# Four-layer graph stack: last three turns reordered, last graph's layers 2 and 3 in other buffers

**Profile.** The page is one execution under the profiler, slowest core; times in us unless marked ns, Lnnn a source line. Parts: engine busy times, 40 slices in busy tenths (PEclk is TensorE's granted clock), DMA queues, the critical chain, the costliest instruction groups (busy, mean ns, idle before and its releaser), DMA issues.

```text
span 974.9 us, 20824 instructions
## 1 busy us (share of the span) xinstructions
PE 950.5 (98%) x7123; PEld 909.0 (93%) x7123; DVE 785.5 (81%) x2969; ACT 686.2 (70%) x1410; POOL 682.4 (70%) x717
## 2 busy tenths in 40 slices
PE   9899999999999999999999999999999999999985
PEld 8789999999999999999999999999999999999885
DVE  4557788888888888888888888888888888888764
ACT  3456677777777777777777777777777777777632
POOL 2556777877777787777777877677787777777642
PEclk9799999999999999999999999999999999999999
DMA  8112122222222222133232211222222122220200
GB/s 254 39 49 61 55 71 61 61 45 55 71 66 71 71 50 66 34 71 70 68 72 61 60 46 54 71 66 72 72 49 59 41 71 68 59 50 22 45 11 23
DMA packets 72410, 59.99 MB, mean 62 GB/s; under 512 B 15600, under 2 KB 71920, under 8 KB 72304
## 3 DMA queue, kind: packets, MB, share of 16 engines
q1 hardware_dynamic: 72304, 58.65, 22.4%
HBM read 50.21 MB, written 8.42 MB: 60 GB/s over the span
## 4 chain that ended last, share of the span: by engine, by line
PE 91%; DVE 4%; SPq 1%; ACT 1%; issue 1%; POOL 1%; DMA 1%; POOLq 0%; DVEq 0%; ACTq 0%
PE ps L1087 45%; PE ps L1094 23%; PE ps L1076 14%; PE ps L1193 3%; PE ps L1186 2%; PE ps L1181 2%; SPq L263 1%; PE ps L1282 1%; PE ps L1220 1%; PE ps L1100 1%; DMA b_bc<-in_b 1%; DVE sm L764 0%; PE ps L1136 0%; ACT RA L467 0%; ACT X L472 0%
## 5 line engine op out<-in xcount | busy, mean ns | idle before, releaser
L357 POOL TENSOR_TENSOR sm<-sm,minus_half 128x2 f32<-128x2 f32 x128 | 100.5, 785 | 107.3 <-DVE sm L775 105.8
L1087 PE MATMUL ps<-Y,RB 128*128 128x258 f32 x768 | 111.7, 289 | 4.3 <-DVE Y L779 3.7
L472 ACT ACTIVATE X<-Z,sm 128x256 f32<-128x256 f32 x190 | 103.7, 597 | 17.0 <-DVE Z L1016 10.5
L1087 PEld LDWEIGHTS ps<-Y,RB 128*128 128x128 f32 x768 | 99.2, 192 | 5.3 <-DVE Y L779 4.2
L764 DVE BATCH_NORM_STATS2 sm<-Z 128x6 f32<-128x256 f32 x256 | 95.7, 416 | 2.3
L353 POOL TENSOR_TENSOR RB<-E,RB 128x512 fp32r<-128x512 f32 x64 | 82.6, 1291 | 6.2 <-ACT RB L467 5.8
L1076 PE MATMUL ps<-wk_hi,RA 128*128 128x512 f32 x256 | 85.7, 396 | 0.2 <-DVE Y L779 0.2
L353 POOL TENSOR_TENSOR RL<-R,RH 128x1024 fp32r<-128x1024 f32 (+1 forms) x32 | 75.6, 2363 | 2.3 <-ACT RH L467 2.3
L467 ACT ACTIVATE Y<-ps 128x512 fp32r<-128x512 f32 x96 | 57.5, 599 | 26.7 <-DVE K L905 25.1
L353 POOL TENSOR_TENSOR RB<-U,RB 128x512 fp32r<-128x512 f32 x32 | 41.6, 1300 | 49.3 <-ACT RB L467 49.3
L467 ACT ACTIVATE RA<-ps 128x512 fp32r<-128x512 f32 x64 | 38.3, 598 | 51.0 <-PE ps L1193 51.0
(11 more groups left out here) (201 smaller groups left out, 3277.8 us busy)
## 6 DMA issues: line engine op xcount, KB each, us to landing
A<-in_adjT SPq DMA_DIRECT2D x96, 256.0 KB, 3.4
xT<-in_xT SPq DMA_DIRECT2D x32, 256.0 KB, 2.8
x<-in_x SPq DMA_DIRECT2D x32, 256.0 KB, 3.1
out_x<-O SPq DMA_DIRECT2D x32, 256.0 KB, 2.2
w_bc<-deg_rows SPq DMA_DIRECT2D x32, 128.0 KB, 4.4
st_w<-in_W2T SPq DMA_DIRECT2D x1, 512.0 KB, 5.8
st_w<-in_W1T SPq DMA_DIRECT2D x1, 512.0 KB, 5.7
deg_rows<-sm SPq DMA_DIRECT2D x32, 1.0 KB
```

The lines of the kernel that those rows point to most:

```text
L357: pool.tensor_tensor(rstd(l, g), veps(l, g), minus_half[:, :], ALU.pow).then_inc(s["rs" + l], 1)
L472: last = act.activation(dst[:, t, :], src[:, t, :], ACT.Identity, bias=nbias(l, g)[:, t:t + 1], scale=rstd(l, g)[:, t:t + 1])
L1087: pe.matmul(out, lhs(i, k, a), rhs(i, k, b), start=(i % per_bank == 0 and k == 0 and m == 0), stop=False)
```

**Timings so far.**

| what | value |
|---|---|
| median of three runs | 976.24 us (974.69 to 977.57) |
| the profiled execution | 976.65 us, span 974.9 us |
| mean granted TensorE clock | 0.992 of full speed |
| busy share of the span | TensorE 98%, VectorE 81%, ScalarE 70%, GpSimd 70% |
| last first product of layer 2 (graph 31) starts | 930.79 us |
| VectorE's half of the last hidden ReLU (L802) starts | 939.77 us |
| last second product of layer 2 ends | 953.87 us |
| last layer 3 projection starts | 960.29 us |
| last aggregation ends | 966.97 us |

**Computes.**

```python
def _layernorm(x, axis=-1, eps=1e-05): ...
# layer 0: attention weighted by adj
weight = adj * jnp.exp(jnp.einsum('bqd,bkd->bqk', query, keyt))
weight = weight / jnp.sum(weight, axis=2, keepdims=True)
out0 = jnp.einsum('bqk,bkd->bqd', weight, value)
# layer 1: three powers of a transition matrix
alpha = A * jnp.exp(leaky_relu(sj + si + ab)); transition = alpha / sum(alpha)
H = sum over k of (Xk @ Wk[k] + bk[k]), Xk = transition @ Xk;  out1 = relu(H)
# layer 2: two hypergraph convolutions, a layer norm over 512 hidden features between them
h = jax.nn.relu(hypergraph_conv(x, adj, W1, b1))
h = layer_norm(h, gamma, beta)
out2 = hypergraph_conv(h, adj, W2, b2) + x
# layer 3: own and aggregated features
agg = jnp.einsum('bij,bjf->bif', adj, x) / jnp.maximum(deg, EPS)
out3 = relu(jnp.concatenate([x, agg], axis=2) @ W.T)
# x = _layernorm(x + out) after each layer
```

**Change tried.** Turns 0 to 32 keep their order. Turns 33, 34 and 35 (and 36 on ScalarE and GpSimd) get lists of their own on GpSimd, ScalarE, VectorE and TensorE. For the last graph (`at() == B`) the hidden activations go to `ps[0]` instead of `ps[2]`, the sum and the sum of squares over the hidden features are made by one-column products on TensorE into `ps[1]`, and layer 3 uses `ps[1]`, `X1`, `R1` and `Z0`. The first product of layer 2 is split into `uT` (high terms) and `uT_low`.

```diff
+        def layer3(last):
+            return (ps[1], X1, R1[:, 0:NT, :], Z0) if last else (ps[3], X3, R3, Z3)
+        def hidden(last, c):
+            return bank(0 if last else 2, c // 2)[:, c % 2]
+        last_sums = ps[1][:, 0, 0:2 * NT].rearrange("p (t c) -> p t c", c=2)
...
 # GpSimd, turns 34 and 35
+                elif k == B + 2:
+                    run(aT_lo, 4); run(r_lo, 3); run(rs2, 3); run(yf_lo, 3); run(rs4, 5); run(rs3, 3)
+                else:
+                    run(aT_lo, 4); run(rs4, 5)
...
 # ScalarE
-                act.activation(bank(2, 1), R2[:, 2:4, :], ACT.Square).then_inc(s["sq"], 1)
+                act.activation(E0[:, :, :] if at() == B else bank(2, 1), R2[:, 2:4, :], ACT.Square).then_inc(s["sq"], 1)
...
             def x3(g, at, loaded):
-                freed(act, s["z4"], at(1))
-                normalise(X3, Z2, "3", "x3", g, at)
+                if at() < B:
+                    freed(act, s["z4"], at(1))
+                normalise(layer3(at() == B)[1], Z2, "3", "x3", g, at)
...
+                elif k == B + 2:
+                    run(r, 3); run(r_hi, 3); run(sq, 3); run(x3, 4); run(x3T_hi, 4); run(yf_hi, 3)
+                    run(outp, 5); run(yb_hi, 4); run(ya_sb, 4); run(x3, 3)
+                elif k == B + 3:
+                    run(x3T_hi, 4); run(aT_hi, 4); run(yb_hi, 4); run(ya_sb, 4); run(outp, 5)
...
 # VectorE
             def yf(g, at, loaded):
                 dve.wait_ge(s["rs2"], at())
+                if at() == B:
+                    dve.wait_ge(s["y_ps"], at())
...
+                elif k == B + 1:
+                    run(u, 2); run(z3, 3); run(stats3, 3); run(other_hidden, 2); run(z4, 4)
+                    run(other_hidden_lo, 2); run(hstat, 2); run(x2b, 2); run(yf, 2)
+                    run(x3T_lo, 3); run(stats4, 4)
+                elif k == B + 2:
+                    run(z3, 3); run(stats3, 3); run(other_x3, 3); run(yb_lo, 4); run(x3T_lo, 3)
+                    run(z4, 4); run(yb_lo, 3); run(stats4, 4)
+                else:
+                    run(z4, 4); run(stats4, 4)
...
 # TensorE
             def h(g, at, loaded):
...
                 pe.wait_ge(s["u_hi"], at())
-                freed(pe, s["z3"], at(1))
+                if at() == B:
+                    pe.wait_ge(s["dinv"], at())
+                else:
+                    freed(pe, s["z3"], at(1))
...
+            def column_sums(c, parts):
+                for i in range(NT):
+                    for k in range(HT_):
+                        last = pe.matmul(last_sums[:, i, c:c + 1], parts[k // 2][:, k % 2, tl(i)], ones[:, 0:1],
+                                         start=(k == 0), stop=(k == HT_ - 1))
+                return last
+
+            def y_last(g, at, loaded):
...
+                pe.wait_ge(s["r"], at())
+                pe.wait_ge(other, OTHER["r"])
+                column_sums(0, (R2[:, 0:2, :], R2[:, 2:4, :]))
+                pe.wait_ge(s["r_hi"], at())
+                pe.wait_ge(s["z3"], at(1))
+                high_terms(weighted(2), lhs, rhs, HT_, "lhs", per_bank=1)
+                pe.wait_ge(s["sq"], at())
+                column_sums(1, (S2, E0)).then_inc(s["ss_ps"], 1)
+                pe.wait_ge(s["r_lo"], at())
+                pe.wait_ge(other, OTHER["r_lo"])
+                low_terms(weighted(2), lhs, rhs, HT_, "lhs", per_bank=1).then_inc(s["y_ps"], 1)
...
+                elif k == B + 1:
+                    run(uT, 2); run(ag, 4); run(uT_low, 2); run(u2, 3); run(h, 2)
+                    busy(bank(1, 1)[:, 0], 8)
+                    run(y_last, 2); run(x3T, 3)
+                elif k == B + 2:
+                    busy(bank(1, 1)[:, 0], 12)
+                    run(u2, 3); run(yab, 4)
+                    busy(bank(1, 1)[:, 0], 10)
+                    run(x3T, 3); run(ag, 4)
+                else:
+                    run(yab, 4)
+                    busy(bank(0, 1)[:, 0], 8)
+                    run(ag, 4)
```

More of the change, by code:

```diff
@@ L441, in tick @@
             def tick(run, k):
[L442 to L460, removed]
+                if k < B + 2:
+                    run(xT_lo, 0)
+                    run(rs4, 5)
+                    run(aT_lo, 4)
+                    run(w1_lo_step, 2)
+                    run(rs0, 1)
+                    run(r_lo, 3)
+                    run(rs1, 2)
+                    run(rs2, 3)
+                    run(x2_lo, 2)
+                    run(yf_lo, 3)
+                    run(xb, 0)
+                    if k == 1:
+                        later_weights()
+                    run(u_lo, 2)
+                    run(T, 1)
+                    run(rs3, 3)
+                    run(pT, 0)
+                    run(T_lo, 1)
+                    run(pT_lo, 0)
+                elif k == B + 2:
+                    run(aT_lo, 4)
+                    run(r_lo, 3)
+                    run(rs2, 3)
+                    run(yf_lo, 3)
+                    run(rs4, 5)
+                    run(rs3, 3)
+                else:
+                    run(aT_lo, 4)
+                    run(rs4, 5)
             walk(B, tick, 6)
@@ L590, in r @@
                 for k in range(HT_ // 2 if at() == B else HT_):
-                    last = act.activation(R2[:, k, :], bank(2, k // 2)[:, k % 2], ACT.Relu, bias=b1_col[:, k:k + 1])
+                    last = act.activation(R2[:, k, :], hidden(at() == B, k), ACT.Relu, bias=b1_col[:, k:k + 1])
                 last.then_inc(s["r"], 1)
@@ L644, in tick @@
[L644 to L672, removed]
+                if k < B:
+                    run(xT_hi, 0)
+                    run(x3T_hi, 4)
+                    run(HTb_step, 1)
+                    run(r, 3)
+                    run(w1_hi_step, 2)
+                    run(sq, 3)
+                    run(r_hi, 3)
+                    run(G_hi_step, 1)
+                    run(outp, 5)
+                    run(x1, 1)
+                    if k == 1:
+                        layer3_high()
+                    run(x1T_hi, 1)
+                    run(ya_sb, 4)
+                    run(yb_hi, 4)
+                    run(x2, 2)
+                    run(x2_hi, 2)
+                    if k == 0:
+                        act.wait_ge(p_done, 2)
+                    run(v_hi_step, 0)
+                    run(yf_hi, 3)
+                    run(zs, 1)
+                    run(y2_hi, 1)
+                    if k == 0:
+                        act.wait_ge(p_done, 4)
+                    run(t_hi, 0)
+                    run(u_hi, 2)
+                    run(e1, 1)
+                    run(aT_hi, 3)
+                    run(eT, 0)
+                    if k == 0:
+                        layer1_high()
+                    run(T_hi, 1)
+                    run(y1_sb, 1)
+                    run(x3, 3)
+                    run(pT_hi, 0)
+                    if k == 0:
+                        layer2_high()
+                elif k == B:
+                    run(xT_hi, 0)
+                    run(x3T_hi, 4)
+                    run(HTb_step, 1)
+                    run(r, 3)
+                    run(w1_hi_step, 2)
+                    run(sq, 3)
+                    run(r_hi, 3)
+                    run(G_hi_step, 1)
+                    run(outp, 5)
+                    run(x1, 1)
+                    run(x1T_hi, 1)
+                    run(ya_sb, 4)
+                    run(yb_hi, 4)
+                    run(x2, 2)
+                    run(x2_hi, 2)
+                    run(yf_hi, 3)
+                    run(zs, 1)
+                    run(y2_hi, 1)
+                    run(u_hi, 2)
+                    run(e1, 1)
+                    run(aT_hi, 3)
+                    run(T_hi, 1)
+                    run(y1_sb, 1)
+                    run(x3, 3)
+                elif k == B + 1:
+                    run(x3T_hi, 4)
+                    run(r, 3)
+                    run(w1_hi_step, 2)
+                    run(sq, 3)
+                    run(r_hi, 3)
+                    run(outp, 5)
+                    run(ya_sb, 4)
+                    run(yb_hi, 4)
+                    run(x2, 2)
+                    run(x2_hi, 2)
+                    run(yf_hi, 3)
+                    run(u_hi, 2)
+                    run(aT_hi, 3)
+                elif k == B + 2:
+                    run(r, 3)
+                    run(r_hi, 3)
+                    run(sq, 3)
+                    run(x3, 4)
+                    run(x3T_hi, 4)
+                    run(yf_hi, 3)
+                    run(outp, 5)
+                    run(yb_hi, 4)
+                    run(ya_sb, 4)
+                    run(x3, 3)
+                elif k == B + 3:
+                    run(x3T_hi, 4)
+                    run(aT_hi, 4)
+                    run(yb_hi, 4)
+                    run(ya_sb, 4)
+                    run(outp, 5)
+                else:
+                    run(outp, 5)
@@ L801, in other_hidden @@
                     for k in range(HT_ // 2, HT_):
```

(192 more changed lines are left out.)

118 lines of the change are left out of this document (15 added, 103 removed).

**Effect.** The kernel needs nearly the same time, 0.21% less.

| | kernel before | kernel after |
|---|---|---|
| median, 20 runs each | 976.1 us (974.17 to 980.85) | 973.89 us (971.24 to 979.0) |
| ratio to before, 95% interval | 1 | 0.9979 (0.997 to 0.9989) |
| profiled execution, its span | 976.65 us, 974.9 us | 972.41 us, 970.6 us |
| last column-sum products of graph 30 start (L1282, then L1419) | 925.06 us | 922.70 us |
| tail: from there to the end of the span | 49.84 us | 47.90 us |

The kernel became 0.2% faster, by 2.2 us between the medians. The two spans differ by 4.3 us, but 2.36 us of that lie ahead of the tail, in turns whose order the change keeps: the graphs before it ended earlier in this execution. So traces are compared by their tails (970.6 - 922.70 = 47.90 us), measured from the last 128x1 products of graph 30. The tail is 1.94 us shorter, which agrees with the medians.

A forecast was written before the change was run, and what follows sets the result against it. The last graph's dependency chain, from about 925 us on, was taken to set the end. A nearly level start, 4.0 us gained in the middle and a level end gave 976.2 to 972.2 us; predicted 972.3 us, range 970.0 to 975.2 us.

The forecast's parts named there:

- nearly level start: Start of the last graph's turn: TensorE starts 1.3 us later, about cancelled by two buffers; hidden product near 935.4 against 934.99 us.
- the middle: Hidden product to YF of the last graph: ReLU and high part go first; YF near 946.2 instead of 950.17, 4.0 us gained.
- level end: After YF: up to 0.8 us gained in layer 3 is taken back by graph 30's aggregation; final 7.9 us stay.
- buffers of layer 3: Last graph's layer 3 no longer waits for graph 30's total: up to 0.8 us, taken back by graph 30's aggregation (1.6 us).
- buffer of the hidden product: Start of the last turn: hidden product need not wait for graph 30's Z, about cancelling TensorE's 1.3 us later start.
- way to no gain: TensorE at low clock through hidden product, sums and second weights: some 4 us of products double, ending at 976.5 us.
- The sums: Last graph's column sums on TensorE: 16 short matmul instructions each where 4 took 0.50 us, estimated 1.4 to 2.0 us per set.
- The moments: Between the last graph's second sums and YF: moments and pow take 1.6 us, so YF comes near 946.2 us.

**Why the kernel got 2 us faster and not 4.**

The forecast was a time of 972.3 us (4.0 us less), from a later but nearly level start, 4.0 us gained in the middle, and a level end. The median is 973.89 us against 976.1: inside the stated range, in the direction forecast and by the mechanism forecast, but by half the size. The gain of 0.21% falls in the class "within 0.3%", to which the forecast gave 0.25, and not in "faster by over 0.3%" with 0.68.

The place of the miss is read in the tail, the time from graph 30's last column sums to the end of the span. It shrank from 49.84 to 47.90 us, by 1.94 us. Its milestones are the hidden product (first weights of graph 31, the last graph) and YF, VectorE's write of the tile that graph 31's last hypergraph product reads. YF was forecast 21.1 us into the tail and came at 23.34 us, against 25.11 us before: 1.77 us gained and not 4.0. Of the 2.2 us that are missing the start has 1.05 us and the middle 1.15 us.

**Main cause of the gain: the order in the middle.** The forecast said that ReLU, high parts and second weights of the last graph gain by not standing behind graph 30's normalisation, transposition and projection. With that order alone put back the kernel took 978.66 us and its tail 53.84 us, 5.9 us more than with the change and 4.0 us more than before. About 1.6 us of the 5.9 are a low clock that fell on graph 30's projection in that trace. Nothing else in the change gains as much; without the order the other parts lose. In the kernel after itself the stretch from hidden product to YF took 11.95 us against 15.18 us before: 3.23 us gained, where the forecast had 4.4 us, less 0.4 us lost at the start.

**The buffers of layer 3: right in size, and a condition of the rest.** The forecast gave up to 0.8 us for them, taken back by graph 30's aggregation ahead of the last projection. In the traces the last transposition gained 2.44 us since the tail's start, the projection behind it 1.85 us and the last aggregation 1.90 us, where YF had gained 1.77 us: 0.67 us came and 0.59 us went again, and the end was level, as forecast. But with layer 3 in its old buffers under the new order the kernel took 978.67 us, with a tail of 51.93 us: the buffers are what lets graph 30's layer 3 be put off at all.

**The start: a term that was left out, about 1 us.** The forecast had the first product wait for graph 30's YF and start 1.3 us later, about 0.9 us won back by the other buffer of the hidden product, and so the hidden product 0.4 us later (10.3 us into the tail). The wait was as said (1.47 us later) and so was the buffer. What the sum took as unchanged was the length of the stretch at the low clock. The forecast named a longer one only as its way to no gain, and gave it nothing in the sum. Behind 3.96 us of idle time the 24 products ahead of graph 30's second hypergraph product took 5.28 us, behind 2.49 us in the kernel before 4.31 us: 0.97 us more, and the hidden product started 11.39 us into the tail, 1.46 us later than before. The low level of 1.2 GHz lasted through the first product, the aggregation and the low terms. With 32 filler products in the gap the clock stayed at 1.00, the 24 products took 2.93 us, the tail fell to 45.46 us and the median to 970.51 us (ratio 0.9938, interval 0.9923 to 0.9953, against 0.9979, 0.997 to 0.9989). With the aggregation first, as before the change, the traced tail was 45.55 us, yet the median only 972.92 us, with a scatter of 6.7 us. So the new start gave back 2.35 us in this trace, and no part of putting the first product first showed a gain.

The loss is not fixed. In four traces that share this start graph 30's second product began 9.74 us into the tail (the kernel after), 9.50 us (layer 3 in its old buffers), 8.85 us (the middle order put back) and 8.68 us (the sums on VectorE). The Trainium skill, page "TensorE: Matmul & The Clock Gate", section "What's actually happening", says of a kernel's start that the number of matmuls run cold varies from run to run, as the activity monitor runs free of the kernel. Here, in the middle of a kernel, the spread of 1.06 us over one trace each of four kernels agrees with that.

**The buffer of the hidden product** was forecast to about cancel what the late start costs. In the kernel before it shared a PSUM area with graph 30 and waited until 934.99 us for VectorE to have read that area into Z; the high part of its own operand was there at 933.92 us. In the kernel after it started at 934.09 us, right behind that high part. The first line is the kernel before, the second the kernel after:

```profile
933.29 0.63 ACT L467 ACTIVATE RB<-U 128x512 fp32r<-128x512 f32 x1 [3.27 <-DVE U L952]
933.41 0.63 ACT L486 ACTIVATE RB<-U 128x512 fp32r<-128x512 f32 x1 [5.73 <-DVE U L1032]
```

From the end of the high part to the hidden product it was 1.07 us before and 0.05 us after, so the traces show about 1.0 us saved. With the clock held the hidden product started 8.99 us into the tail, 0.94 us earlier than before. No run put this buffer back alone.

**The middle: 1.15 us short, in three small pieces.** From the hidden product's start to the sums it was 4.16 us, where 3.9 were forecast. From the start of the first sums to the end of the last it was 5.63 us (938.25 to 943.88), where 5.3 were forecast. From there to YF (946.04 us) it was 2.16 us, where 1.6 were forecast.

**The sums: the price held, the choice was not weighed.** The forecast priced each set of one-column products, with which TensorE sums the hidden features, at 1.4 to 2.0 us. They took 1.78 us (938.25 to 940.03) and 1.70 us (942.05 to 943.75), inside that. What it did not ask is whether VectorE would have been cheaper. VectorE's ReLU to YF took 8.81 us, and 7.96 us with the sums on VectorE; at a held clock that made the tail 0.88 us shorter (44.58 against 45.46 us). So moving the sums to TensorE was no gain in the traces. Whether it costs anything in the median stays open (971.63 us over four runs against 970.51 us over four).

**The moments,** the means and variances between sums and YF, were the largest of the three pieces. One part is a GpSimd subtraction of two numbers a row. GpSimd's timeline of the kernel after has it for graphs 30 and 31:

```profile
925.14 0.20 POOL L431 TENSOR_TENSOR sm<-eps_col,sm 128x2 f32<-128x2 f32 x1 [1.19 <-DVE sm L1050]
...
944.66 0.57 POOL L431 TENSOR_TENSOR sm<-eps_col,sm 128x2 f32<-128x2 f32 x1 [4.05 <-DVE sm L1050]
```

The long one runs beside VectorE's X2b, which the new order puts there:

```profile
944.50 0.68 DVE L1025 SCALAR_TENSOR_TENSOR X2b<-X,b_bc 128x512 f32<-128x512 f32 x1
```

X2b reads two SBUF tiles. In the kernel before the subtraction of graph 31 ran beside a VectorE instruction that reads one tile from SBUF and one from PSUM, begun 0.16 us ahead of it as here, and took 0.20 us:

```profile
949.01 0.68 DVE L779 TENSOR_TENSOR Y<-ps,Y 128x512 fp32r<-128x512 f32 x1
949.17 0.20 POOL L423 TENSOR_TENSOR sm<-eps_col,sm 128x2 f32<-128x2 f32 x1 [4.15 <-DVE sm L969]
```

In all seven traces with X2b in the new place it took 0.57 or 0.58 us. The Trainium skill, page "SBUF — State Buffer", section "Who interferes with whom", says that a VectorE instruction with two SBUF inputs contends with a GpSimd instruction that reads SBUF. The traces agree, with 0.57 against 0.20 us; no run moved X2b alone, so the cause of these 0.37 us is well supported but not shown by an experiment.

**The forecast's way to no gain** was the low clock lasting through hidden product, sums and second weights. It lasted longer than before, but the clock was full again before the hidden product. The 976.5 us given for that case are not its own sum, as 4 us on top of 972.2 make 976.2.

**What to carry to other kernels.**

In the drain of a software pipeline the last item's chain should stand ahead of the work of earlier items on every engine, and spare buffers of stages that are done are what makes that possible: here taking away the order made the tail 5.9 us longer and taking away the buffers 4.0 us, both more than the whole gain. Then look at every gap that the new order leaves on TensorE and price the clock behind it: the same 24 products took 5.28 us behind a gap of 3.96 us, 4.31 us behind one of 2.49 us and 2.93 us with the gap filled. Fillers in it brought more again than the whole change had (ratio 0.9938 against 0.9979). Compare such small changes by the stretch that they touch, from a common event to the end, and not by spans.

**What the runs showed of the hardware.**

- A gap of 1.81 us ahead of graph 31's second hypergraph product, after some fillers, was followed by a granted clock of 0.70 in the next window, and the drop came when products were already running again (8 in 1.21 us, then 4 in 1.12 us). In the kernel after the gap at that place was 0.81 us and the clock stayed at 1.00, as it did with 14 more fillers in the gap. With the middle order put back, a gap of 1.48 us ahead of graph 30's transposition was followed by 0.66 in the window from 940 us.
- One-column products were hardly cheaper than wide ones: 16 of 128x1 took 1.78 us to the start of the next product (938.25 to 940.03), and 16 of 128x258 just behind them 2.02 us (940.03 to 942.05).
- The stretch ahead of the tail, in the same order in all kernels, ended between 922.70 and 925.24 us in eight traces: a scatter as large as the effect that was looked for.
